# A small sort moved from VectorE to GpSimd, and start-up loads and weight splits in another order

**Trace summary.** The page is one execution under the profiler, slowest core; times in us unless marked ns, Lnnn a source line. Parts: engine busy times, 40 slices in busy tenths (PEclk is TensorE's granted clock), DMA queues, the critical chain, the costliest instruction groups (busy, mean ns, idle before and its releaser), DMA issues.

```text
span 2310.5 us, 73791 instructions
## 1 busy us (share of the span) xinstructions
PE 2260.5 (98%) x28506; PEld 1757.9 (76%) x28506; DVE 1242.8 (54%) x3466; ACT 954.6 (41%) x2459; POOL 40.7 (2%) x88
## 2 busy tenths in 40 slices
PE   7899999999999979999999999999999999999998
PEld 4677777777777677878787878787888888888876
DVE  7677777777777754444444444343434344434443
ACT  5567776677766642222222222232323222322221
POOL 0000000000000000000000000000000000000000
PEclk9999999999999989999999999999999999999999
DMA  7767776777767762131132233123314131331302
GB/s 273 276 239 267 256 279 245 285 269 256 279 245 285 268 220 111 39 111 63 50 111 111 75 111 111 40 73 111 111 51 177 68 111 56 130 111 38 129 20 110
DMA packets 108672, 356.46 MB, mean 154 GB/s; under 512 B 27568, under 2 KB 28720, under 8 KB 78896
## 3 DMA queue, kind: packets, MB, share of 16 engines
q1 hardware_dynamic: 97296, 279.84, 33.5%
q0 software_dynamic: 10112, 72.36, 8.4%
q10 hardware_dynamic: 1056, 1.05, 0.1%
HBM read 218.99 MB, written 134.22 MB: 153 GB/s over the span
## 4 chain that ended last, share of the span: by engine, by line
PE 93%; DMA 3%; DVE 2%; SPq 1%; issue 1%; ACT 0%; DVEq 0%; ACTq 0%
PE bank L1145 19%; PE bank L1279 19%; PE bank L1250 19%; PE bank L1252 10%; PE bank L1281 10%; PE bank L1102 4%; PE bank L1104 4%; PE bank L1103 4%; DMA stage<-w_in 2%; PE bank L1261 1%; PE bank L1288 1%; PE bank L1289 1%; DMA x<-xr 1%; PE bank L1263 1%; DVE wf L852 1%
## 5 line engine op out<-in xcount | busy, mean ns | idle before, releaser
L1250 PE MATMUL bank<-xs,w 128*128 128x128 f16 x8192 | 629.2, 220 | 7.3 <-DVE xs L859 7.3
L1145 PE MATMUL bank<-w,xs 128*128 128x384 f16 x3072 | 559.1, 329 | 5.1 <-DVE w L872 5.1
L1250 PEld LDWEIGHTS bank<-xs,w 128*128 128x128 f16 x8192 | 481.8, 98 | 9.1 <-issue 7.8
L1279 PE MATMUL bank<-y,wf 128*128 128x512 f16 x2048 | 483.8, 379 | 0.8 <-DVE xr L904 0.8
L689 ACT ACTIVATE zh<-bank 128x256 f32<-128x256 f32 x256 | 98.0, 383 | 780.2 <-PE bank L1252 777.3
L1145 PEld LDWEIGHTS bank<-w,xs 128*128 128x128 f16 x3072 | 292.2, 99 | 168.3 <-issue 7.2
L1252 PE MATMUL bank<-xs,w 128*128 128x64 f16 x8192 | 407.6, 193 | 0.0
L900 DVE SCALAR_TENSOR_TENSOR xr<-bank,xr 128x256 f32 (+1 forms) x256 | 108.7, 425 | 432.7 <-PE bank L1289 387.6
L1279 PEld LDWEIGHTS bank<-y,wf 128*128 128x128 f16 x2048 | 197.0, 98 | 186.5 <-DVE xr L904 1.1
L1252 PEld LDWEIGHTS bank<-xs,w 128*128 128x128 f16 x8192 | 337.7, 98 | 0.0
L1281 PE MATMUL bank<-y,wf 128*128 128x256 f16 x2048 | 265.3, 273 | 0.0
(11 more groups left out here) (157 smaller groups left out, 2075.9 us busy)
## 6 DMA issues: line engine op xcount, KB each, us to landing
stage<-w_in SPq DMA_DIRECT2D x68, 1024.0 KB, 8.9
w<-ws POOLq DMA_DIRECT2D x68, 1024.0 KB, 6.4
ws<-wf SPq DMA_DIRECT2D x64, 1024.0 KB, 6.9
out<-xr SPq DMA_DIRECT2D x128, 256.0 KB, 2.4
xr<-x_in SPq DMA_DIRECT2D x31, 1024.0 KB, 8.0
x<-xr SPq DMA_DIRECT2D x31, 1024.0 KB, 4.4
xr<-x SPq DMA_DIRECT2D x124, 256.0 KB, 3.5
wcf<-wc_in SPq DMA_DIRECT2D x128, 32.0 KB, 4.4
```

The costliest lines, as they stand in the source:

```text
L1145: e = mm(zps[q % 2][h][:, 0:384], lhs, rhs[:, k, h * 384:(h + 1) * 384], start=(k == 0 and lhs is a and rhs is wq_h), stop=(k == K - 1 and ...
L1250: mm(both, hi[:, k, c], x_k, start=(k == 0), stop=False)
L1279: mm(fps[m % 2][:, :], wf_h[:, k, c], yhl[:, u, k, :], start=(k == 0), stop=False)
```

**Old kernel.**

- three runs: 2311.88, 2312.5, 2312.79 us; median 2312.5
- the profiled execution: 2312.16 us
- its span, first to last instruction: 2310.5 us
- TensorE busy: 2260.5 us, 98%
- VectorE, ScalarE, GpSimd busy: 54%, 41%, 2%
- mean granted TensorE clock: 0.992 of full speed

**Computes.**

```python
W = wc[ids]                                   # 16 matrices of 64 x 64, over the tokens
h = einsum('bct,bcd->bdt', x, W)              # tokens mixed by the sequence's condition
q, k, v = split(h @ Wqkv + bqkv)              # 3 x 256
x = x + softmax(q k^T / 16) v @ Wo + bo       # phase A of the kernel
y = einsum('bsi,boi->bso', x, w2[ids])        # a 1024 x 1024 matrix for each condition
x = x + y @ Wf.T + b + gated low-rank term    # phase B
```

**Change tried.**

- VectorE keeps the four copies of the sort's products out of PSUM (`dve_copy`; the third goes to a new tile `row_keys`); everything between them (`find_segments`, `order_segments`, `write_order`) becomes GpSimd code, with the same links. The sum over 32 columns becomes a chain of five halving additions.
- TensorE has the first two sort products ahead of the first chunk train, the third behind it, the fourth (20 small products) between steps 0 and 1.
- SP loads unit 0, x group 1 and unit 1 ahead of Wo, ag, bl and the gate's bias.
- Wo is cut into four half-chunks of 512 columns; two of them are split in step 0, two in step 1, at `oo(1)` and `oo(3)`. TensorE waits for all four ahead of step 2. `ag` and `bl` are split in the very last step of phase A.
- The four loads of the first condition wait for 8, 16, 24 and 32 finished chunk trains (`PACE`).

```diff
@@ chunks
-        for k in range(2):
-            chunks.append((wo_in[:, k * T:(k + 1) * T], ..., wo_h[:, k, :], wo_l[:, k, :]))
+        for k in range(2):
+            for n in range(0, T, T // 2):
...
@@ sync: start
             load_mix(0, 1)
+            for n in range(2):
+                sp.sem_inc(s_us[n], 16)
+            load_unit(0, 0)
+            load_x(0, 1)
+            load_unit(0, 1)
             for n in range(K, NCH):
                 load_chunk(n)
...
-            load_x(0, 1)
-            for n in range(2):
-                sp.sem_inc(s_us[n], 16)
-                load_unit(0, n)
@@ gpsimd: the sort, then load_condition
+            def order_segments():
+                pool.wait_ge(s_sort, S_ROWKEYS)
+                done[0] = S_ROWKEYS
+                for u in range(2):
+                    link(pool.tensor_scalar(less[:, :], row_keys[:, :], KEY[u], None, ALU.is_lt))
+                    n = NC
+                    while n > 0:
+                        dst = less[:, 0:n] if n > 1 else AT[u]
+                        link(pool.tensor_tensor(dst, less[:, 0:n], less[:, n:2 * n], ALU.add))
+                        n //= 2
...
+            find_segments()
+            order_segments()
+            write_order()
+            PACE = 8
                 for t in range(TS):
-                    if n > 0:
+                    if n == 0:
+                        pool.wait_ge(s_z, PACE * (t + 1))
+                    else:
...
-            pool.wait_ge(s_wl, NCH)
+            pool.wait_ge(s_wl, K + 4)
@@ scalar and vector: a_step (chunk_lo on VectorE)
                 def oo(n):
                     if before:
                         out_chunks(*before, out_share(q, n, last))
+                    elif n % 2 == 1:
+                        chunk_hi(K + 2 * q + n // 2)
...
                 if not (last and q == 3):
                     z_hi(i, q + 1)
+                else:
+                    chunk_hi(K + 4)
+                    chunk_hi(K + 5)
                 oo(3)
@@ vector: start
-            sort_parts = (count_conditions, find_segments, order_segments, take_rows)
+            link(dve_copy(1, CNT, trps[0:NC, 0:1]))
...
-                if n < len(sort_parts):
-                    sort_parts[n]()
+                if n == 0:
+                    link(dve_copy(2, UPTO, trps[0:NC, 0:1]))
...
+            dve_copy(3, row_keys[:, :], trps[0:NC, 0:2 * NC]).then_inc(s_sort, 1)
+            a_step(0, 0)
+            dve_copy(4, rows[:, :], trps[0:1, 0:NB + 4 * NLOAD + NSL]).then_inc(s_sort, 1)
@@ tensor: start
             sort_counts()
-            z_part(0, 0, [0], start_up=True)
             sort_upto()
-            z_part(0, 0, [1], start_up=True)
+            z_part(0, 0, range(K), start_up=True)
             sort_keys()
-            z_part(0, 0, [2], start_up=True)
+            a_step(0, 0)
             sort_rows()
-            z_part(0, 0, range(3, K), start_up=True)
-            a_step(0, 0)
             a_step(0, 1)
-            pe.wait_ge(s_wl, K + 2)
+            pe.wait_ge(s_wl, K + 4)
```

More of the change, by code:

```diff
@@ L250, in build @@
         for k in range(2):
-            chunks.append((wo_in[:, k * T:(k + 1) * T], early[:, K * NQ + k * T:K * NQ + (k + 1) * T],
-                           wo_h[:, k, :], wo_l[:, k, :]))
+            for n in range(0, T, T // 2):
+                c = slice(n, n + T // 2)
+                at = k * T + n
+                chunks.append((wo_in[:, at:at + T // 2], early[:, K * NQ + at:K * NQ + at + T // 2],
+                               wo_h[:, k, c], wo_l[:, k, c]))
         chunks.append((ag_in.rearrange("p (k n) -> p k n", k=K), late_f[:, 0:K * RG].rearrange("p (k n) -> p k n", k=K),
@@ L508, in _, with link, find_segments @@
             pool.tensor_copy(ident16[:, :], ident[:, :]).then_inc(s_cst, 1)
+            done = [S_UPTO]
+            def link(ins):
+                done[0] += 1
+                ins.then_inc(s_sort, 1)
+                pool.wait_ge(s_sort, done[0])
+            def find_segments():
+                pool.wait_ge(s_sort, S_UPTO)
+                link(pool.tensor_tensor(START[0], UPTO, CNT, ALU.subtract))
+                link(pool.tensor_scalar(USED, CNT, 1.0, None, ALU.min))
+                link(pool.tensor_scalar(START[1], START[0], float(HALF), 0.0, ALU.subtract, ALU.max))
+                link(pool.tensor_scalar(VALID[0], START[0], float(HALF), USED, ALU.is_lt, ALU.mult))
+                link(pool.tensor_scalar(VALID[1], UPTO, float(HALF), USED, ALU.is_gt, ALU.mult))
+                big = float(4 * NB)
+                for u in range(2):
+                    link(pool.tensor_scalar(KEY[u], START[u], 2.0, big + u, ALU.mult, ALU.add))
+                    link(pool.tensor_scalar(KEY[u], VALID[u], -big, KEY[u], ALU.mult, ALU.add))
+                    link(pool.tensor_scalar(diag[:, u * NC:(u + 1) * NC], ident[0:NC, 0:NC], KEY[u], None, ALU.mult))
+                assert done[0] == S_KEYS
@@ new lines, in order_segments @@
+            def order_segments():
+                pool.wait_ge(s_sort, S_ROWKEYS)
+                done[0] = S_ROWKEYS
+                for u in range(2):
+                    link(pool.tensor_scalar(less[:, :], row_keys[:, :], KEY[u], None, ALU.is_lt))
[4 more added lines that the diff above has]
+                        n //= 2
+                    link(pool.tensor_scalar(load_hot[u], iota_s[0:NC, 0:NLOAD], AT[u], VALID[u], ALU.is_equal, ALU.mult))
+                    link(pool.tensor_scalar(begun[u], iota_s[0:NC, 0:NSL], START[u], VALID[u], ALU.is_ge, ALU.mult))
+                assert done[0] == S_SEGMENTS
@@ new lines, in write_order @@
+            def write_order():
+                pool.wait_ge(s_sort, S_SEGMENTS + 1)
+                done[0] = S_SEGMENTS + 1
+                n = NB + 4 * NLOAD
+                link(pool.tensor_copy(order[0:1, SRC:SRC + NB], rows[:, 0:NB]))
+                link(pool.tensor_copy(order[0:1, NEED:NEED + NSL], rows[:, n:n + NSL]))
+                conds, streams, starts, valid = (rows[:, NB + r * NLOAD:NB + (r + 1) * NLOAD] for r in range(4))
+                link(pool.tensor_copy(order[0:1, COND:COND + NLOAD], conds))
+                link(pool.tensor_copy(order[0:1, STREAM:STREAM + NLOAD], streams))
+                link(pool.tensor_scalar(valid, valid, -float(NSL), 0.0, ALU.mult, ALU.add))
+                link(pool.tensor_tensor(starts, valid, starts, ALU.add))
+                link(pool.tensor_scalar(order[0:1, AFTER:AFTER + NLOAD], starts, float(NSL), None, ALU.add))
+                link(pool.tensor_scalar(late[:, 0:1], rows[:, 0:1], rows[:, 1:2], rows[:, 2:3], ALU.max, ALU.max))
+                link(pool.tensor_scalar(late[:, 0:1], late[:, 0:1], rows[:, 3:4], None, ALU.max))
+                for n, (each, least) in enumerate(((16, 16 * (IA - 1)), (32, 1))):
+                    link(pool.tensor_scalar(late[:, 1:2], late[:, 0:1], float(NB - 8), float(each), ALU.is_ge, ALU.mult))
+                    last = pool.tensor_scalar(order[0:1, BEGIN + n:BEGIN + n + 1], late[:, 1:2], float(least), None, ALU.add)
+                    if n == 0:
+                        link(last)
+                last.then_inc(s_order, 1)
@@ L661, in _ @@
             z_hi(0, 0)
[L662 to L666, removed]
+            a_body(0)
             with act.Fori(1, IA - 1) as i:
@@ L768, in link, with dve_copy @@
                 dve.wait_ge(s_sort, done[0])
+            def dve_copy(n, dst, src):
+                dve.wait_ge(s_sp, n)
+                return v.tensor_copy(dst, src)
             dve.wait_ge(s_ids, 32)
@@ L787, in _ @@
             assert done[0] == S_SLOT
[L789 to L844, removed]
@@ L922, in oo @@
                         residual(*before, out_share(q, n, last))
+                    elif n % 2 == 1:
+                        chunk_lo(K + 2 * q + n // 2)
                 unit_lo(i, q, (0, 1))
@@ L957, in a_step @@
                     z_lo(i, q + 1)
+                else:
+                    chunk_lo(K + 4)
+                    chunk_lo(K + 5)
                 oo(3)
@@ L970, in _ @@
             z_lo(0, 0)
-            for q in range(4):
+            dve_copy(3, row_keys[:, :], trps[0:NC, 0:2 * NC]).then_inc(s_sort, 1)
+            a_step(0, 0)
+            dve_copy(4, rows[:, :], trps[0:1, 0:NB + 4 * NLOAD + NSL]).then_inc(s_sort, 1)
+            for q in range(1, 4):
                 a_step(0, q)
[L973 to L977, removed]
             with dve.Fori(1, IA - 1) as i:
```

8 lines of the change are left out of this document (3 added, 5 removed).

**Effect.** Change in run time: -0.64%.

The changed kernel took 2296.71 us (median of 6 runs, 2296.42 to 2299.36), the kernel before 2311.93 us beside it (6 runs, 2309.27 to 2312.79): ratio 0.9936, interval 0.9927 to 0.9946. The forecast was 2296.3 us. The profiled execution took 2296.87 us, its span 2295.2 us, 15.3 less than before.

The account below looks back on a forecast made before the run. TensorE was taken as the bound, busy nine tenths or more except in the first two slices and at the phase change; 7.9 + 9.3 - 1.3 = 15.9 us off 2312.16 gave 2296.3 us, range 2292 to 2303.

Parts of the forecast that it names:

- Sort off VectorE: Start-up: eighth weight split ends at 20.2 us instead of 25.4, so step 0 starts 5.9 us earlier.
- Unit 0 first: Start-up loads: first weight unit lands near 22.5 us; the 2.31 us wait and 1.6 us of slow products go.
- Steps 0 to 3: Early phase A: steps take 12.1, 13.3, 12.03 and 12.03 us; step 4 starts 7.9 us earlier.
- The 2.4 us wait: Ahead of step 2: TensorE waits 2.4 us for all four half-chunks of the output weights.
- the 0.6 for the half-chunk: Steps 0 and 1: a half-chunk split ahead of the transposed probabilities' lower half costs 0.6 us a step.
- GpSimd's price: Sort on GpSimd: 0.35 us a step, bounded by 0.2 and 1.0.
- rival B: Steps 0 and 1: GpSimd's sort holds up VectorE, costing 3 to 5 us, 2299 to 2301 us; chance 0.10.
- The term "cost 0": Sort on GpSimd: other work hides its steps, so no time lost; cover ends at 0.65 us a step for the sixteen.
- rival D: GpSimd's sort chain: 1.5 us a step loses 19 us, kernel ends at 2315; decides from 1.35 us; chance 0.05.
- Spaced loads: First condition's loads in phase A: step 6 falls to 12.03 us, gaining 9.3; spaced loads cost 0.
- ag and bl in the last step: End of phase A: these uncovered splits delay the last store, losing 1.3 us, bounds 0 to 2.0.
- Rival A: Start-up and steps 0 and 1: TensorE stays at or falls to the lower clock, costing 2 to 5 us; chance 0.15.

Follow-up runs that it names:

- third and fourth runs: Changed kernel with only the sort back on VectorE, 2305.4 us; changed kernel with only SP's old load order back, 2306.49 us.
- run of small additions: Changed kernel plus a hundred unread 16x16 additions on GpSimd behind the written order: 2296.31 us, ratio 0.9933.
- first two runs: Changed kernel with all four first-condition loads at once, 2305.57 us; changed kernel with them in two pairs, 2300.27 us.
- second, third and fourth runs: Changed kernel with first-condition loads in two pairs, 2300.27 us; with the sort back on VectorE, 2305.4; with SP's old load order, 2306.49.
- the last: Changed kernel plus sixty unread 128x256 additions on GpSimd behind the written order: 2300.95 us, ratio 0.9949.
- The two kernels without that pause: Changed kernel with the Wo wait moved to step 2's first output product, 2293.86 us; that plus earlier ag/bl splits and first half-chunks, 2291.95 us.
- two last runs: Changed kernel plus unread GpSimd additions behind the written order: a hundred of 16x16, 2296.31 us; sixty of 128x256, 2300.95 us.
- second run: Changed kernel with the four first-condition loads in two pairs, after 8 and 16 chunk trains: 2300.27 us, ratio 0.9952.

**Why the prediction was right, step by step.**

- **Sort off VectorE.** The eighth split was put at 20.2 us and ends at 20.40; step 0 at 23.5, 23.74 measured, although the conditions' numbers, for which the sort and with it the first chunk wait on VectorE, arrived 1.1 us later in this execution. That it fits so well is part luck: in seven of the eight other executions with the same code up to step 0 the numbers came at about the old time, and step 0 began at 22.7 to 23.2. The sum had left out that VectorE's 1.35 us of idling ahead of 12.71, a wait for the sort's products, would go too; against it came a wait of 0.97 us for ScalarE ahead of the split at 15.96. The clock was taken as high from 16 us, and that is when the products became fast.
- **Unit 0 first.** Landing was put at 22.5 us; the unit issued at 13.98 landed after 6.0, at about 20.0, 2.5 us sooner than put and with nothing gained by it, since ScalarE wants it at 22.5. The waits of the earlier trace rows are gone but for 0.44 us. That most of this pays only together with the sort's move (and the reverse) was in the sum but not said; the third and fourth runs show it.
- **Steps 0 to 3.** 12.1, 13.3 and twice 12.03 were put; 12.55, 13.35 and twice 12.04 came. The 2.4 us wait measured 2.28, the 0.6 for the half-chunk 0.69. The 0.45 missing in step 0 is the wait for GpSimd.
- **GpSimd's price: mis-sized.** 0.35 us a step was taken; 0.85 (9.4 us for eleven) and 0.58 (9.3 for sixteen) came. The reason is that of rival B with the sides changed: the small steps wait for VectorE's splits, and VectorE loses next to nothing (0.02 us a split in the run of small additions). The eleven were done at 20.88, just ahead of their product at about 21.6, and the sixteen 0.48 us too late. The term "cost 0" held by its cover, not by its price; the decisive 1.35 us a step of rival D was far off.
- **Spaced loads.** 9.3 us put, 9.3 measured. A MB was to cost a unit load 2.5 us and costs 0.8 to 2.0; two at once cost 4.4 and 6.4, the latter more than 2.5 each. The slack was put at 3 us and is 3.4 to 3.7 by the first two runs: it holds one MB and not quite two. There is some luck in it: the sum knew only unit loads of 6.8 us, and the loads fell beside such ones. Beside one of 8.9 us a MB might land it at up to 8.9 + 2.0 = 10.9, 4.1 later than 6.8; that is an estimate from these rows, and no run shows it.
- **ag and bl in the last step.** -1.3 put, and the last store is issued 10.58 us after uh where it took 9.30. oh itself starts only 0.8 us later against uh, less than the 1 to 2 that were to be seen; VectorE, busy with the split of `bl` and the residuals behind it, comes to the last ol at 795.53, 3.6 us after uh instead of 2.3. Against the kernel before, uh stands 16.9 us ahead and the store 15.6.
- **Sum.** 15.9 put, 15.3 in the span. At step 4 it is 7.2 instead of 7.9, mostly for GpSimd's 0.48 us in step 0 and a start 0.24 us later than put.
- **Rival A is real, but did not decide.** The pause of about 2.3 us ahead of step 2 left the clock high in the profiles of the changed kernel and of four other executions, and was followed by the lower level in those of the second, third and fourth runs (and in the last, behind a longer pause), at a price of 1.3 to 1.7 us on the twelve products behind it (3.40, 3.73 and 3.81 us instead of 2.12). Of the six executions with the same code up to that pause one had it. What decides it isn't settled. The two kernels without that pause also scatter least, over 1.3 and 1.4 us in five runs each; that the pause makes the scatter of the others is not shown.

**What to carry to other kernels.**

Two causes that end at the same place (a late split and a late load) must be taken away together: alone, one gained 2.1 us at step 1 and the other lost 1.4, where both gained 6.7. Bursts of loads on a second queue hurt the steady queue by their number at once; spacing them within the steady load's slack made 4 MB free here. A chain of tiny steps may move to GpSimd if nothing wants it soon, priced as if each step meets a VectorE split (0.6 to 0.85 us here); wide instructions beside splits cost VectorE up to 0.54 us each here.

**What the hardware showed that was not expected.**

GpSimd and VectorE hold each other up: a 16x16 step of 0.21 us lasts up to 1.29 beside splits (the sort's 16x32 step at 23.95 us 1.80, beside two in a row), and a 0.685 us split 1.23 beside a 128x256 addition. The prediction expected VectorE alone to lose. The Trainium skill (SBUF — State Buffer, "SBUF: two separate sides") states this, for VectorE instructions of two SBUF inputs, as an exclusive lock that goes to whichever starts first, for its whole instruction; the two last runs fit that, with 0.02 us lost by VectorE to small steps and 0.54 to wide ones, though of the small step's 0.21 us and the wide one's 0.73 VectorE lost only a part, so that the lock lasts the whole instruction is not shown here.

The same 2.28 us pause of TensorE, in the same code, left the clock at 1.00 in five profiled executions and was followed by the lower level in one. In that one, the second run, the granted clock over three stretches of 4 us around the pause's end was:

```profile
44.00:48.00 4.00, 1.72 (x16) 1.06 (x14) 2.58 (x7) 3.23 (x8) 0.00 (x0) 1.00 1.00 330
48.00:52.00 4.00, 4.00 (x24) 2.52 (x23) 1.82 (x3) 0.41 (x1) 0.00 (x0) 0.57 0.98 379
52.00:56.00 4.00, 4.00 (x34) 2.66 (x31) 2.18 (x8) 2.80 (x10) 0.00 (x0) 1.00 0.03 9
```

In the run of small additions, whose TensorE work and pause are the same, the second of these stretches was all at the higher level, with 36 products instead of 24:

```profile
48.00:52.00 4.00, 4.00 (x36) 2.81 (x34) 2.21 (x7) 2.34 (x7) 3.12 (x12) 1.00 0.76 285
```
